# Writing out the counted batch loops of a decoder's attention stage

### Which function is being tuned?

```python
x = x + attention(layernorm(x))          # the stage that is changed
x = x + id_experts(layernorm(x))         # 4 experts, chosen by token id
x = x + gated_experts(layernorm(x))      # 8 experts, top 2, and a shared one

def attention(x):                        # b=4, n=512, 16 heads
    q = (x @ Wqa @ Wqb).reshape(b, n, 16, 96)          # 32 plain + 64 rotated
    ckv = x @ Wkva                                     # 128 compressed + 64 for the rotated key
    kv = (ckv[..., :128] @ Wkvb).reshape(b, n, 16, 64) # 32 of key, 32 of value
    qf = concat(q_plain, rope(q_rot)); kf = concat(k_plain, rope(k_rot))
    scores = where(causal, qf @ kf^T / sqrt(96), lowest)
    return (softmax(scores) @ v).reshape(b, n, 512) @ Wo
```

### What does the change do?

The loops over batches on the five engines become loops of the program that builds the kernel: their bodies are laid down once for each batch, with the batch number a constant. Buffers, the order of work on each engine and the counts are the same. One condition in the first layer norm, which told batch 0 by its being a constant, now also asks for zero.

```diff
@@ sync
-            with sp.Fori(0, BATCH - 1) as b:
+            for b in range(0, BATCH - 1):
                 group(b, 1)
                 load_x(b + 1)
...
@@ gpsimd
-            with pool.Fori(0, BATCH - 2) as b:
+            for b in range(0, BATCH - 2):
                 pro(b + 1)
                 epi(b)
                 units(b + 1, True, b)
@@ vector
-                    if not isinstance(b, int):
+                    if not (isinstance(b, int) and b == 0):
                         dve.wait_ge(s_scat, b * (16 * TB) - (16 * TB - 16))
...
-            with dve.Fori(0, BATCH - 2) as b:
+            for b in range(0, BATCH - 2):
                 pro(b + 1)
                 epi(b)
                 units(b + 1, True, b)
@@ scalar
-            with act.Fori(1, BATCH - 1) as b:
+            for b in range(1, BATCH - 1):
                 pro(b)
                 units(b)
@@ tensor
-            with pe.Fori(0, BATCH - 1) as b:
+            for b in range(0, BATCH - 1):
                 units(b)
                 pro(b + 1)
                 epi(b)
```

### Where does the old version spend its time?

The page is one execution under the profiler, slowest core; times in us unless marked ns, Lnnn a source line. Parts: engine busy times, 40 slices in busy tenths (PEclk is TensorE's granted clock), DMA queues, the critical chain, the costliest instruction groups (busy, mean ns, idle before and its releaser), DMA issues. The chain is left out here.

```text
span 1126.7 us, 18585 instructions
## 1 busy us (share of the span) xinstructions
PE 967.6 (86%) x4914; PEld 562.6 (50%) x4915; DVE 471.1 (42%) x1105; ACT 438.9 (39%) x1057; POOL 253.1 (22%) x297
## 2 busy tenths in 40 slices
PE   4599999988888889999659999389878999999993
PEld 2255555546455555555448887243333444444441
DVE  2467636666276654766442332463652000000000
ACT  1267633665246642667223333123211232322321
POOL 1232123121221212221210000340352223232231
PEclk9799999999999999999969999699988999999997
DMA  4432213320232202351023343234475454545542
GB/s 177 112 113 81 71 23 89 119 62 23 45 106 80 73 12 52 136 181 54 10 92 117 118 136 116 84 121 140 161 264 184 101 89 89 98 83 96 89 79 37
DMA packets 47322, 110.25 MB, mean 98 GB/s; under 512 B 7056, under 2 KB 7056, under 8 KB 45456
## 3 DMA queue, kind: packets, MB, share of 16 engines
q1 hardware_dynamic: 24944, 55.06, 17.0%
q0 software_dynamic: 11216, 29.76, 12.1%
q10 hardware_dynamic: 11088, 24.52, 5.9%
HBM read 47.18 MB, written 50.07 MB: 86 GB/s over the span
## 5 line engine op out<-in xcount | busy, mean ns | idle before, releaser
L752 PE MATMUL bank<-KT,QT 96*128 96x512 f32 (+3 forms) x512 | 188.9, 453 | 13.9 <-DMA KT<-KT 10.0
L639 ACT ACTIVATE probs<-bank,negmax 128x128 f32<-128x128 f32 (+3 forms) x256 | 135.4, 529 | 166.2 <-DVE negmax L488 127.5
L488 DVE TENSOR_REDUCE negmax<-bank 128x1 f32<-128x128 f32 (+3 forms) x256 | 124.6, 488 | 71.0 <-PE bank L754 63.4
L1115 PE MATMUL c_H<-w,c_xT 128*128 x312 | 143.4, 602 | 2.0 <-issue 1.3
L761 PE MATMUL bank<-ident,probs 128*128 128x128 f32 x640 | 114.5, 278 | 17.3 <-ACT PTs L678 15.3
L1170 DVE TENSOR_TENSOR c_a<-c_H,c_sil 128x256 f32<-128x256 f32 x51 | 21.6, 424 | 227.4 <-ACT c_sil L1151 227.3
L761 PEld LDWEIGHTS bank<-ident,probs 128*128 128x128 f32 x640 | 70.9, 142 | 79.4 <-issue 42.2
L494 DVE COPY PTs<-bank 128x128 f32<-128x128 f32 (+2 forms) x192 | 92.5, 484 | 39.1 <-PE bank L761 35.9
L1115 PE MATMUL c_Y<-w,c_aT 128*128 (+1 forms) x204 | 96.2, 594 | 1.7 <-ACT c_aT L1157 0.9
L752 PEld LDWEIGHTS bank<-KT,QT 96*128 96x128 f32 x512 | 78.6, 194 | 33.7 <-issue 30.4
L1115 PEld LDWEIGHTS c_H<-w,c_xT 128*128 128x128 f32 x312 | 56.1, 189 | 64.6 <-issue 64.5
(11 more groups left out here) (214 smaller groups left out, 1460.4 us busy)
## 6 DMA issues: line engine op xcount, KB each, us to landing
xn<-xs_c SPq DMA_DIRECT2D x39, 288.0 KB, 3.5
xs_c<-pad ACTq DMA_DIRECT2D x36, 288.0 KB, 2.1
QT<-rEO SPq DMA_DIRECT2D x128, 64.0 KB
w<-in_w SPq DMA_DIRECT2D x8, 1024.0 KB, 5.0
xn<-xs_b SPq DMA_DIRECT2D x19, 256.0 KB, 2.6
ys_b<-xn ACTq DMA_DIRECT2D x19, 256.0 KB, 2.1
xs_b<-pad ACTq DMA_DIRECT2D x18, 256.0 KB, 2.1
w<-in_w SPq DMA_DIRECT2D x9, 512.0 KB, 3.6
```

The costliest lines, as they stand in the source:

```text
L488: v.tensor_reduce(out=negmax[:, u % (2 * LEAD):u % (2 * LEAD) + 1], in_=ps[:, 0:(i + 1) * P], axis=AX.X, op=ALU.max, negate=True).then_inc ...
L639: a.activation(probs[:, u % LEAD, 0:(i + 1) * P], ps[:, 0:(i + 1) * P], ACT.Exp, bias=negmax[:, u % (2 * LEAD):u % (2 * LEAD) + 1], accum_ ...
L752: te.matmul(ps[:, 0:(i + 1) * P], QT[:, slot, i * P:(i + 1) * P], KT[:, slot, 0:(i + 1) * P], start=True, stop=False)
L1115: last = self.nc.tensor.matmul(out, l, r, start=(c == 0 and n == 0), stop=(c == chunks - 1 and n == len(terms) - 1))
```

### How fast was the old version?

| What | Before |
|---|---|
| time, median of three runs | 1124.91 us (1124.88 to 1129.86) |
| span of the profiled execution | 1126.7 us, 18585 instructions |
| TensorE matmul busy (PE) | 967.6 us, 86% |
| TensorE weight load busy (PEld) | 562.6 us, 50% |
| VectorE busy (DVE) | 471.1 us, 42% |
| ScalarE busy (ACT) | 438.9 us, 39% |
| GpSimd busy (POOL) | 253.1 us, 22% |
| mean granted TensorE clock | 0.955 of full speed |
| units of batches 0, 1, 2, 3 begin on TensorE at | 50.63, 179.21, 316.48, 448.14 us |
| last output projection begins at | 553.4 us |

### What was expected?

The prediction took TensorE to bound the attention stage. From 1124.9 us it took 6.4 us, about 3.2 us for each of two looped batches, with nothing from prologue and epilogue, giving 1118.5 us, between 1113 and 1125 us.

### What happened to the run time?

The edit saved 1.2% of the run time.

The kernel takes 1114.2 us after the change (median of four runs, 1112.76 to 1115.43) against 1127.3 us before (median of four, 1124.88 to 1129.86). The ratio is 0.9879 with a 95% interval of 0.986 to 0.9898. The profiled executions span 1126.7 us before and 1110.7 us after, and the second has 17450 instructions where the first has 18585. Of register and branch instructions 1444 are gone, and 309 semaphore instructions have come: in the trace 481 fewer register instructions carry a wait, 422 against 903, and 309 more semaphore instructions do; the matmuls, weight loads and the other engines' work are the same in number. The execution profiled after is the shortest of the four (1112.76 us), so the two spans differ by 16.0 us where the medians differ by 13.1 us.

What follows compares the result with a forecast made beforehand.

Steps and rivals of the forecast that it cites:

- only TensorE's idle time could be saved: Attention units of batches 1 and 2: TensorE bounds, so only its idle time shrinks, about 3.2 us a batch.
- register work between a wait and the instruction behind it: Looped batch's units: ScalarE's hand-offs, 5.4 us behind its exponentials and 5.1 us behind transposes, hold this work.
- part of the difference between looped and written-out batches was VectorE's extra work: Units of batches 1 and 2: VectorE's 3.4 to 5.0 us more work explains part of the 3.6 to 4.7 us idle difference.
- the jump back is hidden and the prologue with the epilogue gains nothing: Prologue with epilogue between batches: no gain; 33.48 us with only TensorE and SyncE looping, 37.53 us put down to clock 0.95.
- longer code costs nothing: Batches 0 and 3, already mostly or wholly written out, run without a pause for instructions; no penalty expected.
- more clock dips could turn the gain into a loss: TensorE's clock: three dips of 4.05 us against the 6.4 us gain end at 1130.7 us; slower by over 0.5%: 0.07.

### Why was the prediction right in its direction and half its size?

The forecast was 1118.5 us from 1124.9 us, a gain of 6.4 us; measured were 1114.2 us from 1127.3 us, a gain of 13.1 us (ratio 0.9879, 0.986 to 0.9898). The main cause of the measured gain is that ScalarE no longer runs a counted loop. Putting ScalarE's loop back alone, with the other engines written out, took the kernel to 1123.27 us, a ratio of 0.9955, so nearly two thirds of the gain went; it returned 9.7 us in the three stretches where the change had gained: 3.06 us in the units of batch 1, 3.06 us in those of batch 2, and 3.59 us in the prologue between them. The remaining third isn't pinned to one cause: VectorE's loop alone returned 1.4 us in the same three stretches, and those of TensorE, GpSimd and SyncE nothing.

- **That only TensorE's idle time could be saved, about 3.2 us for each looped batch: right.** Idle time of the matmuls fell from 10.75 to 7.57 us in batch 1 and from 10.75 to 7.36 us in batch 2. Of the 3.4 us in batch 2, 3.2 us are two waits of TensorE for ScalarE (4.3 to 2.7 us and 2.0 to 0.4 us). That the size came out so well owes something to luck, as the third point shows.
- **That register work between a wait and the instruction behind it was the reason, in ScalarE's hand-offs: right.** With ScalarE's middle batches written out but their batch number kept in a register, the unit stretches took 97.59 and 97.81 us against 94.57 and 94.20 us, with no jump. Whether the arithmetic for waits or that for its stores' addresses counts for more wasn't tried. VectorE's loop alone cost 0.40 and 0.86 us, and TensorE's own, which adds the most instructions (454), nothing: 94.43 and 94.06 us.
- **That part of the difference between looped and written-out batches was VectorE's extra work: not borne out, though it moved the sum little.** After the change the batches with 4.1 us more VectorE work took 94.57 and 94.20 us, and the one without 94.21 us. The allowance for it had taken 0.4 to 1.5 us off each batch. What made it fit is that batch 3, the yardstick, itself became 0.45 us longer, for a reason that isn't known. Two readings behind the allowance were also a little off: by its rows the extra work is 3.2 to 5.0 us and not 3.4 to 5.0, and batch 0 had SyncE in a loop too, which costs nothing (95.23 us in batch 0 with SyncE's and GpSimd's loops put back, 95.25 us without).
- **That the jump back is hidden and the prologue with the epilogue gains nothing: this is the step that failed, for ScalarE.** VectorE's and TensorE's jumps are hidden as forecast: with either loop put back alone this stretch took 33.87 and 33.40 us. The forecast saw the 37.53 us of one such stretch beside 33.48 us in the next, and put the difference down to a granted clock of 0.95. The low clock came behind the stall, here and with ScalarE's loop put back alone, and in none of the six kernels without it: at the jump ScalarE stood idle for 2.96 us with nothing to wait for, TensorE waited 3.12 us for its copy, and then ran 16 matmuls in 8.80 us that otherwise take 7.10 us. The stretch is now 33.76 us, a gain of 3.77 us. Of the three such stretches only this one holds ScalarE's jump, since its loop runs twice and jumps once; the comparison with the neighbour was in the rows, and a row of ScalarE's waits (3.0 us, once, ended by "issue") named the engine.
- **That longer code costs nothing: right.** The written-out batches run at 94.2 to 94.6 us, and in batches 1 and 2 TensorE stood idle with nothing to wait for ("issue") for 0.2 us each. The two instruction queues even carried less, 59 packets in the profile after and 74 in the one before.
- **That more clock dips could turn the gain into a loss: did not happen.** The granted clock is 1.00 in the units of batches 1 to 3 after the change. Batch 1 was even helped: its clock had been 0.98, which made the matmuls' busy time 1.99 us longer. That this is the change's doing isn't shown, since the clock in that batch was also 1.00 with ScalarE's loop put back alone.

So of the forecast's missing 6.7 us, 3.8 us are the jump. Another 2.4 us are the starting point, 1124.9 us as the median of three runs and 1127.3 us of four. The profiled pair lies further apart, by 16.0 us, and holds three more terms: the clock in batch 1's units gave a further 2.0 us, the first scores came 1.0 us sooner, and the unchanged rest of the kernel was 3.2 us shorter. This last figure is not the change's: in eight kernels with the same code there, all profiled for this study, it measured between 545.5 and 554.6 us.

The branch alone is not the price of the jump: ScalarE's record of it is 58 ns long, 2.64 us pass from its end to the next instruction, and with the jump announced 0.39 us.

### What carries over to other kernels?

When a loop's last iteration, or a batch outside it, is already written out, the trace holds the comparison: subtract idle times stretch by stretch, and for the one stretch that stands out, look at every engine's waits for one long "issue" before blaming the clock. A counted loop cost in two places here, register work between a wait and the instruction behind it and a stall at the jump back, and what mattered was which engine stood in the hand-offs that TensorE waits for: 349 more instructions on ScalarE cost 9.7 us, 454 on TensorE took nothing from the units. Nor did every jump's stall count: ScalarE's of 2.64 us held TensorE up, and VectorE's, 2.75 us long, fell into a wait that it had anyway. Where code size forbids writing out, announcing the jump is worth a run: here it cut the stall from 2.62 to 0.39 us in the trace, though the kernel's time didn't show a gain from it.

### What did the runs show of the hardware that was not expected?

A stall of 2.96 us on ScalarE cost TensorE more than its length suggests: 2.03 us more waiting, and 1.70 us of slower matmuls behind it, with the granted clock at 0.50 from 284.74 to 288.15 us. Written-out code on TensorE has the first scores earlier, at 49.60 to 50.10 us in the six kernels without its loop and 50.63 and 50.90 us in the two with it, one of which has no other loop; why isn't known. The granted clock also fell within the units in some executions and not in others (0.98 over a batch, 1.6 to 2.0 us of busy time). Where ScalarE's jump had been announced, the first fall, to 0.50 from 202.72 to 206.13 us, came behind two short waits of TensorE close together, 0.53 and 1.21 us. Two other kernels have the same pair at the same place, 0.51 and 1.21 us, and kept their clock: the one with ScalarE's loop and the one with its registers and no loop. So the pair alone doesn't decide it. The kernel before, whose clock was 0.50 from 202.82 to 206.23 us, has 0.54 and 1.16 us. What decides it stays open.
